# Three tile-by-tile GpSimd adds of the edge weights in place of a long and a short one, and stages in another order

## What was changed

GpSimd's `stage_edges` adds tile 1 to tile 0 as soon as two tiles are there, then tile 2, then tile 3, where it waited for all four before. All three adds are of 128 x 512. The count of GpSimd's steps per slot and round grows by one. The lists of all four engines are replaced; below are the parts of TensorE's, ScalarE's and GpSimd's lists in layer 1 and at the entry of layer 2.

```diff
     "tensor": """
...
-        scores23.2 mix.1 scores23.3 mix.2 x1.0 mix.3 x1.1 xh.0 xh.1 gates.0 x1.2 edges.0 gates.1 xh.2 edges.1 agg.0 x1.3 gates.2
-        edges.2 xh.3 sums1.0 agg.1 gates.3 self.0 edges.3 sums1.1 agg.2 out1.0 self.1 sums1.2 agg.3 self.2 out1.1 sums1.3 self.3
-        out1.2 out1.3 x2.1 x2.0 cheb01.1 x2.2 cheb01.0 cheb01.2 x2.3 cheb23.1 cheb23.0 cheb01.3 cheb23.2 cheb23.3 lap1.1 lap1.3
...
+        mix.2 x1.0 mix.3 x1.1 xh.0 xh.1 gates.0 x1.2 edges.0 gates.1 xh.2 edges.1 agg.0 x1.3 gates.2 xh.3 edges.2 agg.1 gates.3
+        sums1.0 edges.3 agg.2 sums1.1 self.0 agg.3 self.1 sums1.2 out1.0 self.2 out1.1 sums1.3 self.3 out1.2 x2.0 out1.3 x2.1
+        cheb01.0 cheb01.1 cheb23.0 x2.2 cheb23.1 x2.3 cheb01.2 cheb01.3 cheb23.2 cheb23.3 lap1.1 lap1.3 lap2.1 lap2.3 x3.0 m0.0
...
     "scalar": """
...
-        norm0.3 edges.1 sums1.0 x1.3 gates.2 xh.3 edges.2 sums1.1 gates.3 self.0 edges.3 sums1.2 self.1 sums1.3 self.2 self.3
...
+        xh.1 gates.0 x1.2 edges.0 gates.1 xh.2 norm0.3 edges.1 x1.3 sums1.0 gates.2 xh.3 edges.2 sums1.1 gates.3 edges.3 sums1.2
+        self.0 self.1 sums1.3 self.2 norm1.0 self.3 x2.0 norm1.1 x2.1 cheb01.0 norm1.2 cheb01.1 norm1.3 x2.2 x2.3 cheb23.0
...
     "gpsimd": """
...
-        spread3.3- spread0.0 spread0.1 x1.0 spread0.2 x1.1 x1.2 spread0.3 edges.0 sums1.0 edges.1 sums1.1 edges.2 sums1.2 x1.3
-        edges.3 sums1.3 spread1.0 spread1.1 spread1.2 spread1.3 cheb23.0 cheb23.1 cheb23.3 cheb23.2 spread2.0 spread2.1 m0.0
...
+        v4.2- v4.3- spread3.1- spread3.2- spread3.3- spread0.0 spread0.1 spread0.2 x1.1 x1.0 spread0.3 edges.0 edges.1 x1.2
+        sums1.0 sums1.1 edges.2 x1.3 sums1.2 edges.3 sums1.3 spread1.0 spread1.1 spread1.2 spread1.3 cheb23.0 cheb23.1 cheb23.2
...
-    ["neg_mean0", "var0", "rstd0", "shift0", "bias1", "half_sum1", "edge_sum1", "sum_lo",
+    ["neg_mean0", "var0", "rstd0", "shift0", "bias1", "sum_two", "sum_three", "edge_sum1", "sum_lo",
...
+                pool.wait_ge(edges_ready[s], 2 * TILES * r + TILES + 2)
+                nc.gpsimd.tensor_tensor(S[s][:, 0, :], E[s][:, 0, :], E[s][:, 1, :], ALU.add).then_inc(pool_done[s], 1)
+                pool.wait_ge(edges_ready[s], 2 * TILES * r + TILES + 3)
+                pool.wait_ge(pool_done[s], POOLS * r + POOL["sum_two"])
+                nc.gpsimd.tensor_tensor(S[s][:, 0, :], S[s][:, 0, :], E[s][:, 2, :], ALU.add).then_inc(pool_done[s], 1)
                 pool.wait_ge(edges_ready[s], 2 * TILES * (r + 1))
-                nc.gpsimd.tensor_tensor(S[s][:, :, :], E[s][:, 0:2, :], E[s][:, 2:4, :], ALU.add).then_inc(pool_done[s], 1)
-                pool.wait_ge(pool_done[s], POOLS * r + POOL["half_sum1"])
-                nc.gpsimd.tensor_tensor(S[s][:, 0, :], S[s][:, 0, :], S[s][:, 1, :], ALU.add).then_inc(pool_done[s], 1)
+                pool.wait_ge(pool_done[s], POOLS * r + POOL["sum_three"])
+                nc.gpsimd.tensor_tensor(S[s][:, 0, :], S[s][:, 0, :], E[s][:, 3, :], ALU.add).then_inc(pool_done[s], 1)
```

More of the change, by code:

```diff
@@ L38 @@
     "tensor": """
[L39 to L42, removed]
@@ L43 @@
-        scores23.2 mix.1 scores23.3 mix.2 x1.0 mix.3 x1.1 xh.0 xh.1 gates.0 x1.2 edges.0 gates.1 xh.2 edges.1 agg.0 x1.3 gates.2
-        edges.2 xh.3 sums1.0 agg.1 gates.3 self.0 edges.3 sums1.1 agg.2 out1.0 self.1 sums1.2 agg.3 self.2 out1.1 sums1.3 self.3
-        out1.2 out1.3 x2.1 x2.0 cheb01.1 x2.2 cheb01.0 cheb01.2 x2.3 cheb23.1 cheb23.0 cheb01.3 cheb23.2 cheb23.3 lap1.1 lap1.3
-        lap2.1 lap2.3 x3.0 m0.0 x3.1 uh0.0 m0.1 uh0.1 x3.2 r0.0 r0.1 m0.2 v0.1 x3.3 v0.0 rh0.1 m0.3 uh0.2 uh0.3 rh0.0 r0.2 r0.3
@@ L47 @@
-        t0.1 v0.2 t0.0 v0.3 m1.1 rh0.2 m1.0 rh0.3 uh1.1 r1.1 t0.2 v1.1 t0.3 uh1.0 r1.0 m1.2 v1.0 m1.3 rh1.1 uh1.2 r1.2 rh1.0
-        v1.2 uh1.3 r1.3 rh1.2 t1.1 v1.3 t1.0 m2.1 m2.0 t1.2 rh1.3 uh2.0 r2.0 m2.2 t1.3 v2.0 uh2.1 r2.1 rh2.0 v2.1 m2.3 uh2.2
-        t2.0 r2.2 rh2.1 v2.2 m3.0
+        v3.2- t3.0- v3.3- t3.1- m4.0- rh3.2- rh3.3- m4.1- uh4.0- r4.0- uh4.1- t3.2- v4.0- t3.3- m4.2- rh4.0- r4.1- m4.3- v4.1-
+        t4.0- rh4.1- uh4.2- r4.2- x0.0 uh4.3- r4.3- v4.2- v4.3- t4.1- query.0 x0.1 rh4.2- rh4.3- scores01.0 query.1 scores23.0
@@ new lines @@
+        t4.2- scores01.1 x0.2 t4.3- scores23.1 mix.0 x0.3 query.2 query.3 scores01.2 scores01.3 scores23.2 mix.1 scores23.3
+        mix.2 x1.0 mix.3 x1.1 xh.0 xh.1 gates.0 x1.2 edges.0 gates.1 xh.2 edges.1 agg.0 x1.3 gates.2 xh.3 edges.2 agg.1 gates.3
+        sums1.0 edges.3 agg.2 sums1.1 self.0 agg.3 self.1 sums1.2 out1.0 self.2 out1.1 sums1.3 self.3 out1.2 x2.0 out1.3 x2.1
+        cheb01.0 cheb01.1 cheb23.0 x2.2 cheb23.1 x2.3 cheb01.2 cheb01.3 cheb23.2 cheb23.3 lap1.1 lap1.3 lap2.1 lap2.3 x3.0 m0.0
@@ new lines @@
+        x3.1 uh0.0 m0.1 uh0.1 x3.2 r0.0 r0.1 m0.2 x3.3 v0.1 v0.0 m0.3 rh0.1 rh0.0 uh0.3 uh0.2 r0.2 t0.1 v0.2 r0.3 m1.1 rh0.2
+        v0.3 uh1.1 t0.0 t0.2 rh0.3 r1.1 m1.0 v1.1 m1.2 uh1.0 t0.3 r1.0 rh1.1 v1.0 m1.3 uh1.2 t1.1 r1.2 rh1.0 v1.2 m2.1 t1.0
+        uh1.3 r1.3 rh1.2 m2.0 v1.3 t1.2 uh2.0 r2.0 rh1.3 v2.0 m2.2 uh2.1 r2.1 t1.3 v2.1 rh2.0 m2.3 uh2.2 r2.2 uh2.3 t2.0 r2.3
+        rh2.1 v2.2 m3.0 t2.1 v2.3 rh2.2 m3.1 rh2.3 uh3.0 r3.0 uh3.1 r3.1 t2.3 t2.2 v3.0 v3.1 m3.2 m3.3 rh3.1 rh3.0 uh3.2 r3.2
@@ L50 @@
+        uh3.3 r3.3
     """,
     "scalar": """
[L52 to L55, removed]
@@ L56 @@
-        query.1 scores01.0 x0.2 scores23.0 scores01.1 scores23.1 x0.3 query.2 norm3.0- query.3 norm3.1- scores01.2 scores23.2
-        scores01.3 norm3.2- scores23.3 norm0.0 norm3.3- x1.0 norm0.1 x1.1 xh.0 norm0.2 xh.1 gates.0 x1.2 edges.0 gates.1 xh.2
-        norm0.3 edges.1 sums1.0 x1.3 gates.2 xh.3 edges.2 sums1.1 gates.3 self.0 edges.3 sums1.2 self.1 sums1.3 self.2 self.3
-        norm1.0 norm1.1 x2.1 x2.0 norm1.2 cheb01.1 x2.2 norm1.3 cheb01.0 x2.3 cheb23.1 cheb01.2 cheb01.3 cheb23.0 cheb23.2
@@ L60 @@
[L60 to L63, removed]
@@ L64 @@
-        v2.1 split1.3 m2.3 t2.0 r2.2 rsplit2.2 v2.2
+        r3.3- rsplit3.2- t3.0- split3.1- rsplit3.3- t3.1- v3.2- rh3.2- m4.0- v3.3- rh3.3- split3.2- r4.0- split3.3- t3.2-
+        rsplit4.0- v4.0- m4.1- t3.3- m4.2- r4.1- rh4.0- rsplit4.1- m4.3- v4.1- rh4.1- x0.0 r4.2- r4.3- rsplit4.2- rsplit4.3-
+        v4.2- v4.3- query.0 x0.1 rh4.2- rh4.3- scores01.0 query.1 scores23.0 scores01.1 x0.2 scores23.1 norm3.0- x0.3 query.2
+        norm3.1- query.3 scores01.2 scores01.3 scores23.2 norm3.2- scores23.3 norm0.0 norm3.3- x1.0 norm0.1 x1.1 xh.0 norm0.2
@@ new lines @@
+        xh.1 gates.0 x1.2 edges.0 gates.1 xh.2 norm0.3 edges.1 x1.3 sums1.0 gates.2 xh.3 edges.2 sums1.1 gates.3 edges.3 sums1.2
+        self.0 self.1 sums1.3 self.2 norm1.0 self.3 x2.0 norm1.1 x2.1 cheb01.0 norm1.2 cheb01.1 norm1.3 x2.2 x2.3 cheb23.0
+        cheb01.2 cheb01.3 cheb23.1 cheb23.2 cheb23.3 lap1.1 lap1.3 norm2.0 x3.0 norm2.1 x3.1 m0.0 norm2.2 m0.1 x3.2 norm2.3 r0.1
+        x3.3 r0.0 rsplit0.1 v0.1 rsplit0.0 m0.2 m0.3 rh0.1 v0.0 rh0.0 r0.2 t0.1 split0.1 rsplit0.2 v0.2 r0.3 m1.1 rh0.2
@@ new lines @@
+        rsplit0.3 v0.3 t0.0 split0.0 t0.2 r1.1 split0.2 rh0.3 rsplit1.1 m1.0 v1.1 t0.3 r1.0 rh1.1 rsplit1.0 v1.0 m1.2 split0.3
+        t1.1 m1.3 r1.2 rh1.0 rsplit1.2 t1.0 v1.2 split1.0 r1.3 rh1.2 m2.0 split1.1 rsplit1.3 v1.3 t1.2 r2.0 rh1.3 m2.1 rsplit2.0
+        v2.0 split1.2 r2.1 t1.3 rsplit2.1 split1.3 m2.2 rh2.0 v2.1 m2.3 r2.2 t2.0 split2.0 r2.3 rh2.1 rsplit2.2 v2.2 m3.0 t2.1
+        rsplit2.3 split2.1 v2.3 rh2.2 m3.1 rh2.3 r3.0 r3.1 t2.2 rsplit3.1 t2.3 split2.2 v3.1 rsplit3.0 split2.3 m3.2 m3.3 v3.0
@@ L65 @@
+        rh3.0 r3.2 rh3.1 split3.0
     """,
     "vector": """
[L67 to L74, removed]
@@ L75 @@
-        m0.3 rh0.0 r0.2 r0.3 t0.1 t0.0 m1.1 rh0.2 rh0.3 r1.1 t0.2 m1.0 r1.0 t0.3 m1.2 rh1.1 r1.2 m1.3 rh1.0 t1.1 r1.3 t1.0 rh1.2
-        m2.0 t1.2 rh1.3 m2.1 r2.0 t1.3 r2.1 m2.2 rh2.0 t2.0 r2.2 m2.3
+        r3.2- rh3.1- t3.0- r3.3- t3.1- rh3.2- m4.0- rh3.3- r4.0- t3.2- m4.1- t3.3- m4.2- r4.1- rh4.0- m4.3- last.0- spread3.0-
+        rh4.1- x0.0 r4.2- r4.3- last.1- spread3.1- query.0 x0.1 rh4.2- rh4.3- query.1 last.2- scores01.0 scores23.0 scores01.1
+        spread3.2- last.3- x0.2 spread3.3- x0.3 query.2 scores23.1 query.3 sums0.0 spread0.0 scores01.2 scores23.2 scores01.3
@@ new lines @@
+        sums0.1 scores23.3 spread0.1 sums0.2 x1.0 spread0.2 sums0.3 x1.1 xh.0 spread0.3 xh.1 x1.2 edges.0 xh.2 edges.1 x1.3 xh.3
+        edges.2 sums1.0 edges.3 sums1.1 self.0 sums1.2 self.1 out1.0 spread1.0 self.2 sums1.3 out1.1 spread1.1 self.3 out1.2
+        x2.0 spread1.2 out1.3 spread1.3 x2.1 cheb01.0 cheb01.1 x2.2 x2.3 cheb23.0 cheb01.2 cheb01.3 cheb23.1 cheb23.3 cheb23.2
+        lap1.1 lap_lo.1 lap1.3 lap_lo.3 lap2.1 spread2.0 lap2.3 spread2.1 x3.0 spread2.2 x3.1 spread2.3 m0.0 m0.1 x3.2 x3.3 r0.1
@@ L77 @@
+        r0.0 m0.2 rh0.1 m0.3 r0.2 t0.1 rh0.0 r0.3 rh0.2 m1.1 t0.0 t0.2 r1.1 rh0.3 m1.0 t0.3 r1.0 rh1.1 m1.2 t1.1 r1.2 rh1.0 m1.3
+        t1.0 r1.3 rh1.2 m2.0 t1.2 r2.0 rh1.3 m2.1 r2.1 t1.3 m2.2 rh2.0 m2.3 t2.0 r2.2 r2.3 rh2.1 t2.1 m3.0 rh2.2 m3.1 rh2.3 r3.1
```

(13 more changed lines are left out.)

## What the kernel has to compute

```python
def _L1_gnn_ref(x, adj, Wi, bi, We, be, Wn, bn, Wm, bm):
    x_h = jax.nn.elu(x @ Wi + bi)
    a_src = x_h @ We[:H, 0]
    a_tgt = x_h @ We[H:, 0]
    e = jax.nn.sigmoid(a_tgt[:, :, None] + a_src[:, None, :] + be[0])
    mask = adj + ALPHA * (1.0 - (adj != 0).astype(adj.dtype))
    e = e * mask
    agg = jnp.einsum('bij,bjh->bih', e, x_h)
    self_part = x_h * jnp.sum(e, axis=-1, keepdims=True)      # the sum of the edge weights
    recv = jnp.concatenate([agg, self_part], axis=-1)
    recv = jax.nn.elu(recv @ Wn + bn)
    return jnp.concatenate([recv, x_h], axis=-1) @ Wm + bm
...
x = _layernorm(x + _L0_gnn_ref(x, adj, ...))   # attention with tanh, exp and adj as mask
x = _layernorm(x + _L1_gnn_ref(x, adj, ...))
x = _layernorm(x + _L2_gnn_ref(x, adj, ...))   # Chebyshev filter, two products with adj
x = _layernorm(x + _L3_gnn_ref(x, adj, adj, ..., 5))   # gated recurrence, five steps
```

## The kernel as it stood

| what | value |
|---|---|
| time, median of 3 runs | 1865.59 us (1865.43 to 1866.7) |
| the profiled execution's own time | 1866.44 us |
| its span | 1864.3 us |
| TensorE matmuls busy | 1775.7 us (95%) |
| ScalarE busy | 1451.2 us (78%) |
| VectorE busy | 1298.0 us (70%) |
| GpSimd busy | 1100.7 us (59%) |
| TensorE's granted clock, mean | 0.996 of full speed |
| chain that ended last | PE 72%, ACT 19%, DVE 6%, POOL 1% |

### Its profile

One profiled execution on the slowest core, in us unless ns is written; L12 is line 12 of the kernel. 1 busy time (PEld: TensorE's weight loads), 2 busy tenths in 40 slices (PEclk: granted clock), 3 DMA queues, 4 the chain that ended last, 5 costly groups with the idle time before them and its releaser, 6 DMA issues.

```text
span 1864.3 us, 27034 instructions
## 1 busy us (share of the span) xinstructions
PE 1775.7 (95%) x9517; PEld 1439.7 (77%) x9517; DVE 1298.0 (70%) x3018; ACT 1451.2 (78%) x2922; POOL 1100.7 (59%) x1175
## 2 busy tenths in 40 slices
PE   6999998999989999899998999999999999999997
PEld 5688886888868888588886888868887788877885
DVE  6875577755777558775687756877568775677665
ACT  5768796788967889677897778976889678896787
POOL 4646646467474664646746576455664556645666
PEclk9999999999999999999999999999999999999998
DMA  2000001000000001000010000100001000000000
GB/s 81 18 1 1 1 12 35 1 1 1 18 29 1 1 1 39 8 1 1 1 46 1 1 1 1 46 1 1 1 1 46 1 1 0 1 24 1 1 1 24
DMA packets 13481, 20.97 MB, mean 11 GB/s; under 512 B 2720, under 2 KB 5024, under 8 KB 13216
## 3 DMA queue, kind: packets, MB, share of 16 engines
q1 hardware_dynamic: 10768, 18.68, 3.0%
q10 hardware_dynamic: 2576, 0.53, 0.1%
HBM read 10.82 MB, written 8.39 MB: 10 GB/s over the span
## 4 chain that ended last, share of the span: by engine, by line
PE 72%; ACT 19%; DVE 6%; POOL 1%; issue 1%; ACTq 1%; DVEq 0%; POOLq 0%
PE psA L1089 8%; PE psA L1090 8%; PE psA L1016 4%; ACT X L458 4%; PE psA L898 4%; PE psB L903 4%; PE psB L905 4%; PE psB L904 4%; ACT E L476 3%; PE psA L904 2%; PE psA L903 2%; PE psA L905 2%; PE psA L1124 2%; PE psB L1115 2%; PE psB L1113 2%; PE psA L1121 2%
## 5 line engine op out<-in xcount | busy, mean ns | idle before, releaser
L407 POOL TENSOR_TENSOR xT_lo<-E,xT_hi 128x512 fp32r<-128x512 f32 x160 | 207.0, 1294 | 182.7 <-ACT xT_hi L574 182.0
L458 ACT ACTIVATE X<-X,shift,rstd 128x128 f32<-128x128 f32 x512 | 211.8, 505 | 64.0 <-POOL shift L378 63.8
L1089 PE MATMUL psA<-adjT_hi,nh_hi 128*128 128x512 f32 x640 | 256.5, 401 | 4.7 <-DVE nh_lo L700 4.0
L1090 PE MATMUL psA<-adjT_hi,nh_lo 128*128 128x512 f32 x640 | 253.0, 395 | 0.0
L402 POOL TENSOR_TENSOR xT_lo<-H,xT_hi 128x512 fp32r<-128x512 f32 x160 | 218.5, 1367 | 57.5 <-ACT xT_hi L582 44.6
L412 POOL TENSOR_TENSOR S<-S,H 128x512 f32<-128x512 f32 x160 | 206.9, 1293 | 48.1 <-ACT S L570 46.6
L373 POOL TENSOR_TENSOR neg_mean<-zero_cols,mv 128x4 f32<-128x4 f32 x128 | 30.7, 240 | 311.5 <-DVE mv L716 311.5
L852 DVE SCALAR_TENSOR_TENSOR E<-E,H 128x512 f32<-128x512 f32 x160 | 127.3, 803 | 76.1 <-ACT E L564 75.1
L857 DVE SCALAR_TENSOR_TENSOR psA<-E,psA 128x512 f32<-128x512 f32 x160 | 110.6, 691 | 99.0 <-ACT psA L578 99.0
L700 DVE TENSOR_TENSOR gT_lo<-psA,gT_hi 128x512 fp32r<-128x512 f32 x160 | 108.9, 684 | 73.2 <-ACT gT_hi L560 73.2
L1089 PEld LDWEIGHTS psA<-adjT_hi,nh_hi 128*128 128x128 f32 x640 | 120.2, 188 | 38.4 <-DVE nh_lo L700 10.1
(11 more groups left out here) (236 smaller groups left out, 5463.9 us busy)
## 6 DMA issues: line engine op xcount, KB each, us to landing
xin<-in_x SPq DMA_DIRECT2D x32, 256.0 KB, 3.1
out<-X SPq DMA_DIRECT2D x32, 256.0 KB, 2.0
E<-in_adj SPq DMA_DIRECT2D x1, 1024.0 KB, 6.9
S<-in_L_gnn_w_w SPq DMA_DIRECT2D x3, 128.0 KB, 6.5
S<-in_L_gnn_weight SPq DMA_DIRECT2D x1, 192.0 KB, 6.7
S<-in_L_gnn_u_w SPq DMA_DIRECT2D x2, 64.0 KB, 6.8
Wm_sb<-in_L_gnn_Wm ACTq DMA_DIRECT2D x1, 128.0 KB, 6.0
v_sb<-in_L_gnn_v ACTq DMA_DIRECT2D x1, 64.0 KB, 1.7
```

Of the source, the lines that this page charges most:

```text
L407: nc.gpsimd.tensor_tensor(xT_lo[s][:, :], rh[s], xT_hi[s][:, :].bitcast(F32), ALU.subtract).then_inc(pool_done[s], 1)
L458: last = nc.scalar.activation(X[s][:, t, :], X[s][:, t, :], ACT.Identity, scale=rstd[s][:, t:t + 1], bias=shift[s][:, t:t + 1])
L1089: nc.tensor.matmul(psA[s][:, :], hi, adjT_hi[:, m, :], start=(m == 0), stop=False)
L1090: last = nc.tensor.matmul(psA[s][:, :], lo, adjT_hi[:, m, :], start=False, stop=(exact and m == TILES - 1))
```

## Expected

TensorE, busy 95% of the span, was taken to bound the kernel. Gate copies (2.4 us) and layer 2's entry (6 us) gave together 8 us, less 2 to 3 for layer 3: 1865.6 - 5.6 = 1860 us, range 1848 to 1871.

## On the chip

About level: a run takes 0.48% more time than it did.

| | before | after |
|---|---|---|
| time, median of 5 runs each | 1865.43 us (1865.17 to 1866.7) | 1875.61 us (1872.47 to 1876.93) |
| ratio, with its 95% interval | | 1.0048 [1.0037, 1.0058] |
| the profiled execution's own time, and its span | 1866.44 us, 1864.3 us | 1874.01 us, 1872.0 us |

What follows compares the result with a forecast made beforehand.

Steps and rivals of the forecast that it cites:

- TensorE bounds the kernel, and only its idle time can shrink.: Whole kernel: TensorE's matmuls are busy for 95% of the span and their work is unchanged, so only idle time can shrink.
- The adds alone are worth almost nothing, since TensorE does not wait for GpSimd's sum.: GpSimd's edge sum: no wait for it stands among TensorE's waits, so the tile-by-tile adds alone gain almost nothing.
- up to 2.4 us: Edge sum on GpSimd: one add of 1.27 us left behind the last tile, up to 2.4 us less latency per slot.
- The order is worth more: 2.4 us from the gate copies.: Layer 1, waits for gate copies (15.8 us): xh.3 fills slot 2's gap, saving 0.3 us a round, 2.4 us in all.
- 6 us at the entry of layer 2, because out1.3 now stands between two transpositions.: Entry of layer 2: out1.3 between x2.0 and x2.1 lets cheb01 find its low part ready, saving 6 of 11.6 us.
- The self product's wait stays, as sums1.3 and self.3 stay neighbours.: Layer 1: TensorE's self product waits for VectorE, 6.3 us in all, and that wait stays.
- I give back 2 to 3 us for layer 3.: Layer 3: its order is shuffled without an evident gain, so new waits there cost 2 to 3 us.
- The way to the other side that was named, 1874 us with 1 us more a round,: Slot 0's norm or shuffled layer 3 comes too late: 1 us more waiting in eight rounds; slower by over 0.2%: 0.23.

## Review

### Why the prediction was wrong

The forecast was 1860 us, 0.3% faster, with 1848 to 1871 as the range. The kernel took 1875.61 us against 1865.43, a ratio of 1.0048 [1.0037, 1.0058].

**The main cause, over half of it: the start of the first round.** The stage lists serve round 0 too, and there VectorE has one-time work (a test of the adjacency, constants of the weights) that no other round has. The new list puts the mix of slot 0 (its attention product) ahead of the query of slot 2. In round 0, TensorE then waited 3.58 us for VectorE's masked scores, and behind the wait the granted clock was 0.53 over 3.6 us. With layer 0 of round 0 alone put back into the old order the kernel took 1870.61 us, a ratio of 1.0021 [1.0012, 1.0031] in place of 1.0048: 5.0 us, 0.27 of the 0.48%. With the order left as it is and 14 useless matmuls put into that wait it took 1870.91 us (1.0029 [1.0019, 1.0040]), and the granted clock stayed at 1.00: 3.5 us of the 5.0 came back by the ratios, though the intervals of 1.0029 and 1.0048 overlap. In the traces the 16 + 16 matmuls of the mix took 1.95 + 1.95 us again in place of 2.52 + 3.17, which is 1.8 us; another 1.1 us is an earlier begin of the mix. So the fallen clock is a part of the start's loss: 1.8 us in this trace, 2.9 us in another run's (there the mix took 6.66 us in all in place of 3.7), 3.5 us by the ratios.

The loss also differs from execution to execution. Four profiles have the new order in layer 0. In two TensorE waited 3.58 and 3.08 us ahead of the mix, the granted clock then fell to 0.53 and 0.51, and the first layer 1 began at 57.75 and 59.26 us. In the third, with the new order and the old adds, the wait was 2.59 us, the clock stayed at 1.00 and layer 1 began at 55.03; in the fourth the wait was filled, and it began at 54.85. The kernel before has 54.65. A part of the difference is a collision that nobody planned: the first instruction of VectorE's adjacency test took 1.68 us beside an add of GpSimd in the first profile, 1.18 in the second, and 0.70 and 0.68 in the other two. That the wait decides whether the clock falls is argued from these few profiles and not shown; and with the old layer 0 one profile has a wait of 3.65 us and 6.8 us at 0.50, and its layer 1 still began at 54.31. Why a fall costs little there stays open.

The Trainium skill, page "TensorE: Matmul & The Clock Gate", section "What's actually happening", has the half rate as the default that activity lifts and idleness brings back; these traces agree, with 0.53 behind 3.58 us of idle time. The forecast did not look at the first round at all. It took the steady round of the trace, times eight, and put the start at nothing without a reason.

**The rest: the rounds, 0.21% by the ratio that is left with the start put back.** A steady round took 228.99 us after and 228.54 before; with a round 0 that is 1.04 us longer and an end that is 0.81 us longer this makes 4.6 us of the 7.7 in the traces. Layer 1 and the head of layer 2 grew by 0.71 us, the rest shrank by 0.26. With only the order of layer 3 and of layer 0 behind it kept from the change, the round took 228.17 us and the kernel 1863.49 us (0.9988), so layers 1 and 2, with their adds, hold all of the loss within a round.

Step by step:

- *"TensorE bounds the kernel, and only its idle time can shrink."* Right for the whole launch: 9517 matmuls in both, busy for 1775.7 and 1777.7 us. Within a round the modelled busy time moved: up by 0.37 us in layer 1 and down by 0.34 in the rest.
- *"The adds alone are worth almost nothing, since TensorE does not wait for GpSimd's sum."* Wrong. With the adds alone changed the kernel took 1870.87 us, 1.0021 [1.0012, 1.0030]. A wait that is absent from the rows may be absent by a hair: GpSimd finished the low part of slot 3's sum 0.31 us before TensorE took it; with three adds TensorE waited for it in every round, 2.3 us in all. The saving of "up to 2.4 us" supposed that GpSimd waits for tiles, and in the old order it did so for 5.1 us in the whole launch, while from slot 1 on its tiles mostly lay ready. Three dependent adds take 4.08 us there, the long and the short one 3.68, and the round grew from 228.54 to 229.17 us.
- *"The order is worth more: 2.4 us from the gate copies."* The wait went and the gain did not come. The gate copies' wait fell from 15.8 to 8.8 us in all, but the product put into the gap waits for its own low part, 0.77 us in round 3: those waits into psB rose from 14.3 to 22.2 us.
- *"6 us at the entry of layer 2, because out1.3 now stands between two transpositions."* Wrong, and the largest term of the forecast. Those waits rose from 11.6 to 13.3 us. The forecast looked at TensorE's list only. VectorE's list has the residual and the statistics of slot 3 ahead of the low part. After, VectorE and then TensorE:

```profile
793.13 0.66 DVE L786 TENSOR_TENSOR X<-psB,X 128x512 f32<-128x512 f32 x1
793.82 0.87 DVE L714 BATCH_NORM_STATS2 stat<-X 128x6 f32<-128x128 f32 x4
794.72 0.38 DVE L720 BATCH_NORM_AGGREGATE mv<-stat 128x2 f32<-128x6 f32 x4
795.02 0.66 DVE L704 TENSOR_TENSOR xT_lo<-psA,xT_hi 128x512 fp32r<-128x512 f32 x1
```

```profile
795.73 0.44 PE L907 MATMUL psA<-C_hi,xT_hi 128*128 128x384 f32 x1 [1.17 <-DVE xT_lo L704]
```

- *"The self product's wait stays, as sums1.3 and self.3 stay neighbours."* It grew from 6.3 to 9.1 us, 0.35 us a round: VectorE has another slot's residual, statistics and elu work in front, without a gap from 783.29 us to the self product's write at 786.57, since out1.0 moved back by 5 us on TensorE.
- *"I give back 2 to 3 us for layer 3."* The wrong sign: the shuffled layer 3 was the one part that gained, 0.26 us a round inside the change and 0.37 us alone.
- *The way to the other side that was named, 1874 us with 1 us more a round,* came near in time (1875.61 us) by coincidence and not in place: a round lost 0.45 us and not 1, and the start the rest.

**What the two parts of the change do to each other.** With the new order and the old adds the kernel took 1884.95 us (1.0099); with both, 1.0048; with the new adds in the old order, 1.0021. The adds cost 0.2% in one order and save 0.5% in the other. In the new order GpSimd waits for tiles (20.1 us in all), so splitting the sum does shorten the path. Its work there also meets VectorE's writes: those with both inputs in SBUF took 753 ns before, 965 after and 1194 with the new order and long adds, while those with one input in PSUM stayed at 683 to 685. With the long adds TensorE then waited 5.4 us for these writes and 3.0 us for GpSimd's sum, two rows that the whole change does not have; they are 1.05 of the 1.6 us that its round is longer. The Trainium skill, page "GPSIMD Engine Reference", section "Key points", says that GpSimd shares its SBUF interfaces with VectorE and contends with VectorE instructions that have two SBUF inputs; the trace agrees on both sides of that condition.

**What stays open.** Which move inside layer 1 makes the 0.71 us was not tried one by one. By the traces TensorE's idle time in that stretch rose by 0.34 us and its modelled busy time by 0.37. The busy part fits the four matmuls with the ones that take the sum's high part: two of them in place of one now stand straight behind a long product (0.80 us each), and their mean went from 538 to 644 ns, 0.42 us a round. The idle part is a balance: 0.9 us less for the gate copies and 0.7 us less in two smaller waits, against 0.8 and 0.2 us more for low parts and 0.35 us more for the self product; these rows alone do not sum to the rise, as gaps too short for a row count as idle too. No run takes one of these moves alone, so which of them could be undone for a gain is argued and not shown.

### What to carry to other kernels

A list of stages that serves every round is also the list of the first one: look at round 0 by itself, since its one-time work shifts what is late, and an idle stretch of a few us there can cost more through the clock behind it than through its own length. Profile more than one execution of such a start: it does not go the same way each time. Before an instruction off the critical path is made longer, read how much earlier than its reader it ends, not whether the reader waits; and splitting one to start it early pays only where it does wait for its parts. When a filler is moved into a gap, follow what the next stage needs through the lists of all engines: twice here the gap only changed its name.

### What the runs showed of the hardware that was not expected

- GpSimd's dependent adds of 128 x 512 took 1.27 us each but started 1.41 us apart, so that three cost 4.08 us where a 128 x 1024 and a 128 x 512 one cost 3.68.
- Idle time of 3.58 us on TensorE in the start was followed, from 36 us on, by 3.6 us at a granted clock of 0.53; 3.08 us in another run by at least 6 us at 0.51. Behind 2.59 us in a third run it stayed at 1.00, and so it did with matmuls in place of the wait.
- VectorE's tensor-scalar instruction of 128 x 1024 took 1.68 us where a GpSimd add of 128 x 512 had begun 0.17 us before it. In two other runs it began first and took 0.68 and 0.70 us, and the add took 1.68 and 1.61 us in place of 1.29.
- VectorE's 128 x 512 write with two SBUF inputs took up to 59% longer in the mean (1194 against 753 ns) beside GpSimd's adds, and GpSimd's first add itself went from 1273 ns in the old order to 1454 in the new; the form with a PSUM input did not change.
